# A macaron block with top-2 experts: gathers ahead of all scatters, residual sums started ahead of the expert loop

## The chip, the core and the metric

The kernel runs on one core of one Trainium2 chip. The metric is the device time of one execution in microseconds; lower is better. A core has five engines that work side by side and signal each other by semaphores: TensorE (PE in the profile, its weight loads PEld), VectorE (DVE), ScalarE (ACT), GpSimd (POOL) and SyncE (SP). Here SyncE issues the plain DMA transfers and GpSimd the indirect ones (gathers and scatters of rows by a table of row numbers).

## The reference, cut to what matters

x has 2048 rows of 128 numbers. A mixture of experts stands ahead of an attention with a running sum, and the same mixture of experts stands behind it.

```python
x = x + 0.5 * _L0_ffn_ref(_layernorm(x), Wg, W1, b1, W2, b2)
x = x + _L0_attn_ref(_layernorm(x), ...)           # linear attention, running sums over all rows
x = x + 0.5 * _L0_ffn_ref(_layernorm(x), Wg, W1, b1, W2, b2)

def _L0_ffn_ref(x, Wg, W1, b1, W2, b2):            # 8 experts, 2 for each row
    top_w, top_i = top_k(x @ Wg, 2)
    w_per_expert = ...softmax(top_w) at top_i, 0 elsewhere
    results = 0
    for i in range(8):
        h = gelu(x @ W1[i] + b1[i])                # 128 -> 512
        results = results + w_per_expert[..., i:i+1] * (h @ W2[i] + b2[i])
    return results
```

## The kernel before

Rows are held as 16 tiles of 128 rows (`NT`). The mixture of experts runs as stage f = 0 ahead of the attention and f = 1 behind it, with the same code. It computes only the two chosen experts of each row: the 4096 pairs of a row and an expert are sorted by expert into 32 tiles of 128 pairs (`NL`). Since a tile can hold pairs of two experts, 39 work items (`NS`) go through the loop, one item being a tile and an expert.

A stage has these parts. `gate` and `route` compute the gate, the sorting and the table of rows (`src_row`, `pair_row`). Then the gathers bring, tile by tile, the normalized rows from HBM (`xn_rows`) into `xg`, which is the same memory as `y_back` (L405, in `ffn_moves` on GpSimd). In `experts(f)` on TensorE, step i transposes the gathered tile i + 2 (`transposed_rows`, L1092), forms the first product of item i + 1 (`hidden`, L1074) and the second product of item i - 1 (`output`, L1083). Between them ScalarE copies the transposed tile (L535), clears the tile's place for its result (L536) and applies the gelu (L543); VectorE adds the bias (L828) and adds the item's result into that place (L840, which counts `y_sb`). SyncE streams the weights of each item (256 KB) from HBM. The scatters write a finished tile back to HBM by the pair's row (L413); scatter i waits until item i + 7 is done, because tile i is then complete. When all 32 scatters have landed, SyncE loads the results back in row order (L334, eight transfers of 256 KB), `mix` on TensorE multiplies the first expert's rows by their weight (L1137), and VectorE adds the second expert's (L879).

The sum of x and the weighted b2 is started on TensorE by `mix_start` (L1112: one product with b2 for four tiles; L1115: x of these tiles through the unit matrix). It runs once inside the loop, between steps 1 and 2, for the first four tiles, and three times behind the loop. `w_allT` holds the transposed weights that the b2 product needs; its transposition (L1120) goes into bank 1 of the accumulators.

On GpSimd, `ffn_moves` issues 19 gathers, then a scatter and a gather in turn, then the rest of the scatters (`lag = 18`). A gather also waits until the transposition of the tile five places earlier has been done (`GATHERS = 6` semaphores in a ring). `keep_warm(n)` (L978) puts n matmuls on zeros in places where TensorE has nothing to do; the document calls them fillers. 8 of them (`WARM_EXPERTS`) stand ahead of the loop.

Of the kernel before, what the change touches and what calls it, by code (L numbers as in the profile page):

```python
# [26 lines left out]
P = 128  # L27
RING = 3


def at_least(eng, sem, value):

    if isinstance(value, int) and value <= 0:
        return
    eng.wait_ge(sem, value)


def macaron_kernel(nc, x_d, Wa, ba, Wg, W1b, W2, b2, out_d):
# [15 lines left out]
    WARM_COUNTS, WARM_HOTS, WARM_INVERSE, WARM_EXPERTS, WARM_PREFIX = 8, 4, 4, 8, 8  # L54
# [4 lines left out]
    GATHERS = 6  # L59
# [3 lines left out]
    assert D == P and NS % RING == 0 and GATHERS % RING == 0 and WEIGHTS % RING == 0 and T & (T - 1) == 0  # L63

    with ExitStack() as ctx:
# [3 lines left out]
        def sem(name):  # L69
            return ctx.enter_context(nc.semaphore(name))  # L70
# [170 lines left out]
        gathered = [sem(f"gathered{r}") for r in range(GATHERS)]  # L241
# [19 lines left out]
        w_allT_bank = banks[:, 1, 0:P]  # L261
# [82 lines left out]
        def _(pool):  # L344
# [52 lines left out]
            def ffn_moves(f):  # L397
                pool.wait_ge(xn_stored, 16 * NC * (f + 1))
                pool.wait_ge(table_ready, f + 1)

                lag = 18
                for n in range(NL + lag):
                    if n < NL:
                        at_least(pool, xg_ps, NL * f + n - GATHERS + 1)
                        g.indirect_dma_start(  # L405
                            out=xg[:, n, :], out_offset=None, in_=xn_rows[f][:, :],
                            in_offset=bass.IndirectOffsetOnAxis(ap=src_row[:, n:n + 1], axis=0),
                        ).then_inc(gathered[n % GATHERS], 16)
                    i = n - lag
                    if i >= 0:  # L410

                        pool.wait_ge(y_sb, NS * f + i + E)
                        g.indirect_dma_start(  # L413
                            out=y_rows[f][:, :],
                            out_offset=bass.IndirectOffsetOnAxis(ap=pair_row[:, i:i + 1], axis=0),
                            in_=xg[:, i, :], in_offset=None,
                        ).then_inc(scattered, 16)
# [553 lines left out]
        def _(pe):  # L971
# [74 lines left out]
            def experts(f):  # L1046
                base = NS * f
                pe.wait_ge(table_ready, f + 1)
                keep_warm(WARM_EXPERTS)
# [37 lines left out]
                def transposed_rows(n):  # L1087

                    r = n % GATHERS
                    pe.wait_ge(gathered[r], 16 * (n // GATHERS + 1 + uses(r, GATHERS, NL) * f))  # L1090
                    at_least(pe, xg_sb, NL * f + n)
                    pe.transpose(xg_bank, xg[:, n, :], ident[:, :]).then_inc(xg_ps, 1)  # L1092
# [13 lines left out]
                transposed_rows(0)  # L1106
                hidden(0)
                transposed_rows(1)

                def mix_start(c):  # L1110

                    mm(mix_bank(c), w_allT[:, :], b2_blk[:, c * CH:(c + 1) * CH, :].rearrange("p t n -> p (t n)"),  # L1112
                       start=True, stop=False, skip_group_check=True)
                    for t in range(c * CH, (c + 1) * CH):
                        mm(mix_bank(c)[:, (t % CH) * P:(t % CH + 1) * P], ident[:, :], x[:, t, :],  # L1115
                           start=False, stop=False, skip_group_check=True)
# [5 lines left out]
                if f == 0:  # L1122
                    pe.wait_ge(b2_blk_ready, 1)
                pe.wait_ge(w_allT_sb, f + 1)
                mix_start(0)
                for i in range(2, NS):
                    step(i)
                output(NS - 1, (NS - 1) % RING)

                for c in range(1, NC):  # L1130
                    mix_start(c)
                pe.wait_ge(diag_ready, NT * (f + 1))

# [140 lines left out]
```

## Time and profile before

| | before |
|---|---|
| median of 3 runs | 337.77 us (335.14 to 341.23) |
| the profiled execution's own time | 336.08 us |
| its span | 334.3 us |
| TensorE busy (PE) | 291.0 us, 87% of the span |
| VectorE busy | 219.9 us, 66% |
| ScalarE busy | 148.1 us, 44% |
| GpSimd busy | 191.8 us, 57% |

A row of the timeline gives the start and the duration in us, engine, line, operation, what it writes and reads, how many instructions were merged (x8), and in brackets the idle time ahead of it with what ended that time. "issue" there means that nothing the profile shows was waited for. A matmul of 32-bit numbers counts as two instructions. Where a row names banks, an accumulator bank is written or read.

### The profile page before, as it was taken

Reading aid. Unit: us, or ns where it says so; the run is one execution under the profiler, and the core shown is the slowest. Engines: PE = TensorE matmul, PEld = TensorE weight load, DVE = VectorE, ACT = ScalarE, POOL = GpSimd, SP = SyncE. Lnnn points to the kernel's source line nnn. Section 1 sums busy time; section 2 is a strip of 40 time slices with the busy share of each in tenths; the row PEclk is TensorE's granted clock in tenths of the full one; section 3 lists DMA queues with packets and bytes.
Section 4 is the critical chain, followed back from the end, with each engine's and each line's share of the span. In section 5 each row is a group of like instructions: output and inputs, shape, how many; then the busy total and the mean of one; then the engine's idle time right before and its main releaser. Section 6 shows DMA issues by size and latency. Waiting matters only on the chain.

```text
span 334.3 us, 7879 instructions
## 1 busy us (share of the span) xinstructions
PE 291.0 (87%) x2043; PEld 245.2 (73%) x2048; DVE 219.9 (66%) x601; ACT 148.1 (44%) x451; POOL 191.8 (57%) x243
## 2 busy tenths in 40 slices
PE   0986899999989985889999998586799999989955
PEld 0953489999989965566677676343599999979844
DVE  5989745555544515689999999999545555545413
ACT  1307447675544320343455555175556665533200
POOL 6040575577777741376578777332764777777700
PEclk9999699999999996799999999957999999999997
DMA  7730576677666127000000000021866676654166
GB/s 212 201 129 2 163 202 175 172 200 182 197 191 175 56 69 224 0 0 2 1 0 3 0 3 1 32 94 47 240 169 185 183 186 199 185 160 136 57 179 205
DMA packets 24629, 40.27 MB, mean 120 GB/s; under 512 B 4113, under 2 KB 8337, under 8 KB 24594
## 3 DMA queue, kind: packets, MB, share of 16 engines
q1 hardware_dynamic: 20498, 31.43, 33.3%
q0 software_dynamic: 4096, 8.40, 8.5%
q8 instruction: 19, 0.31, 0.4%
q14 instruction: 16, 0.13, 0.1%
HBM read 32.48 MB, written 7.34 MB: 119 GB/s over the span
## 4 chain that ended last, share of the span: by engine, by line
PE 52%; DVE 16%; DMA 11%; POOL 8%; issue 7%; ACT 4%; POOLq 0%; SPq 0%; DVEq 0%; ACTq 0%
PE banks L1074 17%; PE banks L1083 16%; DMA y_back<-xn_rows,src_row 5%; POOL y_rows L413 4%; PE banks L1197 4%; DVE local L929 3%; DVE prod L925 3%; DMA y_back<-y_rows 3%; POOL y_back L405 2%; PE banks L1092 2%; PE banks L995 2%; PE banks L1173 2%; DVE beats L687 2%; PE banks L1137 2%; DMA y_rows<-y_back,pair_row 1%
## 5 line engine op out<-in xcount | busy, mean ns | idle before, releaser
L405 POOL DMA_INDIRECT y_back<-xn_rows,src_row x64 | 61.7, 963 | 51.9 <-issue 25.1
L1074 PE MATMUL banks<-rows_sb,w1b 128*128 x624 | 83.2, 277 | 1.1 <-ACT rows_sb L535 0.5
L828 DVE TENSOR_TENSOR h_pre<-banks,w1b 128x512 f32<-128x512 f32 x78 | 54.0, 692 | 45.5 <-PE banks L1074 35.0
L1083 PE MATMUL banks<-w,h_act 128*128 x624 | 81.8, 275 | 0.0
L1074 PEld LDWEIGHTS banks<-rows_sb,w1b 128*128 128x128 f32 x624 | 75.8, 192 | 2.0 <-issue 1.6
L1083 PEld LDWEIGHTS banks<-w,h_act 128*128 128x128 f32 x624 | 75.6, 192 | 0.0
L413 POOL DMA_INDIRECT y_rows<-y_back,pair_row x64 | 62.6, 978 | 19.5 <-issue 15.2
L543 ACT ACTIVATE h_act<-h_pre 128x512 f32<-128x512 f32 x78 | 48.5, 622 | 20.0 <-DVE h_pre L828 20.0
L840 DVE SCALAR_TENSOR_TENSOR y_back<-banks,own_item,y_back 128x128 f32 x78 | 27.4, 351 | 30.8 <-PE banks L1083 27.9
L436 POOL TENSOR_TENSOR kv<-qk,vx 128x1024 f32<-128x1024 f32 x16 | 31.5, 1969 | 18.2 <-DVE qk L865 18.2
L535 ACT COPY rows_sb<-banks 128x128 f32<-128x128 f32 x64 | 17.0, 265 | 53.5 <-PE banks L1092 53.5
L1197 PE MATMUL banks<-kv,tri 128*128 128x384 f32 x64 | 24.8, 511 | 1.8 <-POOL kv L436 1.8
L925 DVE TENSOR_TENSOR prod<-banks,qk 128x1152 f32<-128x1152 f32 x16 | 21.6, 1351 | 2.5 <-PE banks L1201 1.9
L1092 PE MATMUL banks<-ident,y_back 128*128 128x128 f32 x64 | 17.9, 279 | 5.4 <-DMA y_back<-xn_rows,src_row 5.4
L879 DVE SCALAR_TENSOR_TENSOR x<-y_back,half_w,banks 128x128 f32<-128x128 f32 x32 | 8.9, 342 | 20.7 <-DMA y_back<-y_rows 17.4
L929 DVE TENSOR_REDUCE local<-prod 128x144 f32<-128x1152 f32 x16 | 21.7, 1353 | 0.6
L978 PE MATMUL banks<-blank 128*128 128x512 bf16 x51 | 19.7, 553 | 0.9 <-issue 0.9
L536 ACT ACTIVATE y_back<-ident 128x128 f32<-128x128 f32 x64 | 20.0, 313 | 0.0
L1137 PE MATMUL banks<-y_back,diag 128*128 128x128 f32 x64 | 12.5, 372 | 8.3 <-DMA y_back<-y_rows 8.3
L1137 PEld LDWEIGHTS banks<-y_back,diag 128*128 128x128 f32 x64 | 11.8, 279 | 9.6 <-issue 5.8
L1197 PEld LDWEIGHTS banks<-kv,tri 128*128 128x128 f32 x64 | 10.9, 189 | 9.0 <-POOL kv L436 4.4
L978 PEld LDWEIGHTS banks<-blank 128*128 128x128 bf16 x56 | 7.3, 135 | 11.3 <-issue 9.6
(203 smaller groups left out, 436.0 us busy)
## 6 DMA issues: line engine op xcount, KB each, us to landing
w1b<-in_W1b SPq DMA_DIRECT2D x78, 258.0 KB
y_back<-y_rows SPq DMA_DIRECT2D x16, 256.0 KB, 5.7
xn_rows<-rows_sb SPq DMA_DIRECT2D x8, 256.0 KB, 2.5
x<-in_L_attn_x SPq DMA_DIRECT2D x4, 256.0 KB, 3.7
y_back<-xn_rows,src_row POOLq DMA_INDIRECT x64, 3.4
y_rows<-y_back,pair_row POOLq DMA_INDIRECT x64
out<-x SPq DMA_DIRECT2D x4, 256.0 KB, 2.3
w_attn<-in_W_attn SPq DMA_DIRECT2D x1, 256.0 KB
```

The lines of the kernel that those rows point to most:

```text
L405: g.indirect_dma_start(out=xg[:, n, :], out_offset=None, in_=xn_rows[f][:, :], in_offset=bass.IndirectOffsetOnAxis(ap=src_row[:, n:n + 1], ...
L413: g.indirect_dma_start(out=y_rows[f][:, :], out_offset=bass.IndirectOffsetOnAxis(ap=pair_row[:, i:i + 1], axis=0), in_=xg[:, i, :], in_off ...
L436: g.tensor_tensor(o4, k4, v4, ALU.mult).then_inc(kv_sb, 1)
L543: s.activation(h_act[:, r, :], h_pre[:, r, :], ACT.Gelu_apprx_tanh).then_inc(h_gelu, 1)
L828: v.tensor_tensor(h_pre[:, r, :].rearrange("p (c n) -> p c n", c=FC), h_bank(r).rearrange("p (c n) -> p c n", c=FC), w1b[:, q, DF:DF + FC] ...
L840: v.scalar_tensor_tensor(out=total, in0=y_bank(r), scalar=own_item[:, bass.ds(i, 1)], in1=total, op0=ALU.mult, op1=ALU.add).then_inc(y_sb, 1)
L925: v.tensor_tensor(prod[:, :].rearrange("p (b e n) -> p b e n", b=3, n=P), prefix_bank.rearrange("p b (e n) -> p b e n", n=P), q4, ALU.mult ...
L929: v.tensor_reduce(local[:, :, :].rearrange("p e h -> p (e h)"), prod[:, :].rearrange("p (g d) -> p g d", d=DH), AX.X, ALU.add).then_inc(lo ...
L1074: last = mm(h_bank(r)[:, c * P:(c + 1) * P], w1b[:, q, c * P:(c + 1) * P], xgT[:, bass.ds(at[i][0], P)], start=True, stop=True)
L1083: last = mm(y_bank(r), h_act[:, r, c * P:(c + 1) * P], w2[:, bass.ds(col + c * P, P)], start=(c == 0), stop=(c == FC - 1))
L1137: last = mm(mix_bank(c)[:, (t % CH) * P:(t % CH + 1) * P], diag[:, t, :], y_back[:, 0, t, :], start=False, stop=True, skip_group_check=True)
L1197: mm(prefix_bank[:, b, :], tri[:, :], kv[:, r, b * n:(b + 1) * n, :].rearrange("p e n -> p (e n)"), start=True, stop=True)
```

## The change

GpSimd issues all 32 gathers, then all 32 scatters. Each gather has a semaphore of its own, and the gathers no longer wait for transpositions. On TensorE `mix_start` is split into `mix_x` and `mix_b2`: x of the first four tiles goes into bank 1 ahead of the loop, the b2 product of these tiles comes behind the loop, and for the other tiles x now comes ahead of b2. `w_allT` is transposed into bank 7 instead, and TensorE waits for its copy ahead of step 3. The fillers ahead of the loop go from 8 to 6; one is added ahead of `hidden(0)`, two behind it, and four behind the loop's last sums, after VectorE's last L840.

```diff
-    WARM_COUNTS, WARM_HOTS, WARM_INVERSE, WARM_EXPERTS, WARM_PREFIX = 8, 4, 4, 8, 8
+    WARM_COUNTS, WARM_HOTS, WARM_INVERSE, WARM_EXPERTS, WARM_PREFIX = 8, 4, 4, 6, 8
+    WARM_FIRST, WARM_MIX = 2, 4
...
-        gathered = [sem(f"gathered{r}") for r in range(GATHERS)]
+        gathered = [sem(f"gathered{n}") for n in range(NL)]
...
-        w_allT_bank = banks[:, 1, 0:P]
+        w_allT_bank = banks[:, 7, 0:P]
...
-                lag = 18
-                for n in range(NL + lag):
-                    if n < NL:
-                        at_least(pool, xg_ps, NL * f + n - GATHERS + 1)
-                        g.indirect_dma_start(... src_row ...).then_inc(gathered[n % GATHERS], 16)
-                    i = n - lag
-                    if i >= 0:
-
-                        pool.wait_ge(y_sb, NS * f + i + E)
-                        g.indirect_dma_start(... pair_row ...).then_inc(scattered, 16)
+                for n in range(NL):
+                    g.indirect_dma_start(... src_row ...).then_inc(gathered[n], 16)
+                for i in range(NL):
+
+                    pool.wait_ge(y_sb, NS * f + i + E)
+                    g.indirect_dma_start(... pair_row ...).then_inc(scattered, 16)
...
                 pe.wait_ge(table_ready, f + 1)
+                mix_x(0)
                 keep_warm(WARM_EXPERTS)
...
-                    r = n % GATHERS
-                    pe.wait_ge(gathered[r], 16 * (n // GATHERS + 1 + uses(r, GATHERS, NL) * f))
+                    pe.wait_ge(gathered[n], 16 * (f + 1))
...
                 transposed_rows(0)
+                keep_warm(1)
                 hidden(0)
+                keep_warm(WARM_FIRST)
                 transposed_rows(1)
...
                 step(1)
+                step(2)
+                pe.wait_ge(w_allT_sb, f + 1)
+                for i in range(3, NS):
+                    step(i)
+                output(NS - 1, (NS - 1) % RING)
+
                 if f == 0:
                     pe.wait_ge(b2_blk_ready, 1)
-                pe.wait_ge(w_allT_sb, f + 1)
-                mix_start(0)
-                for i in range(2, NS):
-                    step(i)
-                output(NS - 1, (NS - 1) % RING)
-
+                mix_b2(0)
                 for c in range(1, NC):
-                    mix_start(c)
+                    mix_x(c)
+                    mix_b2(c)
+                pe.wait_ge(y_sb, base + NS)
+                keep_warm(WARM_MIX)
                 pe.wait_ge(diag_ready, NT * (f + 1))
```

On GpSimd, in stage f = 0, the program before goes on from its constants as follows (`y_back<-xn_rows` is a gather, `y_rows<-y_back` a scatter; the pairs go on to the 32nd gather).

```order
L392 MEMSET state 128x144
L394 TENSOR_TENSOR b_blk<-b_rep,tile_mask 128x2048
L405 DMA y_back<-xn_rows,src_row 128x128 x19
L413 DMA y_rows<-y_back,pair_row 4096x128
L405 DMA y_back<-xn_rows,src_row 128x128
L413 DMA y_rows<-y_back,pair_row 4096x128
L405 DMA y_back<-xn_rows,src_row 128x128
L413 DMA y_rows<-y_back,pair_row 4096x128
```

In the change the same place reads so.

```order
L392 MEMSET state 128x144
L394 TENSOR_TENSOR b_blk<-b_rep,tile_mask 128x2048
L402 DMA y_back<-xn_rows,src_row 128x128 x32
L409 DMA y_rows<-y_back,pair_row 4096x128 x32
L419 TENSOR_TENSOR rstd<-var,minus_half 128x4
```

The first scatter moved from behind the 19th gather to behind the 32nd, and no gather stands behind a scatter any more.

On TensorE, from the last product of `route` to the first expert products, the program before has (L978 is a filler, `blank` its zeros).

```order
L1041 MATMUL banks<-hi_val,lo_hot 128x64 x32
L978 MATMUL banks<-blank 128x512 x12
L1058 TENSOR_LOAD place
L1092 MATMUL banks<-ident,y_back 128x128
L1074 ISA
L1074 MATMUL banks<-rows_sb,w1b 128x128 x4
L1092 MATMUL banks<-ident,y_back 128x128 x2
L1074 ISA
L1074 MATMUL banks<-rows_sb,w1b 128x128 x4
```

The change has there (the filler is L974, the transposition L1088, x into the accumulators L1131).

```order
L1037 MATMUL banks<-hi_val,lo_hot 128x64 x32
L974 MATMUL banks<-blank 128x512 x4
L1131 MATMUL banks<-x,ident 128x128 x4
L974 MATMUL banks<-blank 128x512 x6
L1055 TENSOR_LOAD place
L1088 MATMUL banks<-ident,y_back 128x128
L974 MATMUL banks<-blank 128x512
L1071 ISA
L1071 MATMUL banks<-rows_sb,w1b 128x128 x4
L974 MATMUL banks<-blank 128x512 x2
L1088 MATMUL banks<-ident,y_back 128x128 x2
L1071 ISA
```

x of four tiles came in ahead of the first transposition, and fillers stand on both sides of the first `hidden`.

Behind the last `output` of stage f = 0 the program before has, up to the first mix products (L1137) and the attention's first products (`b_blk` is b2_blk).

```order
L1112 MATMUL banks<-b_blk,w_allT 128x512
L1115 MATMUL banks<-x,ident 128x128 x4
L1112 MATMUL banks<-b_blk,w_allT 128x512
L1115 MATMUL banks<-x,ident 128x128 x4
L1112 MATMUL banks<-b_blk,w_allT 128x512
L1115 MATMUL banks<-x,ident 128x128 x4
L1137 MATMUL banks<-y_back,diag 128x128 x12
L1165 MATMUL banks<-ident,xa 128x128
```

The change has there.

```order
L1136 MATMUL banks<-b_blk,w_allT 128x512
L1131 MATMUL banks<-x,ident 128x128 x4
L1136 MATMUL banks<-b_blk,w_allT 128x512
L1131 MATMUL banks<-x,ident 128x128 x4
L1136 MATMUL banks<-b_blk,w_allT 128x512
L1131 MATMUL banks<-x,ident 128x128 x4
L1136 MATMUL banks<-b_blk,w_allT 128x512
L974 MATMUL banks<-blank 128x512 x4
L1142 MATMUL banks<-y_back,diag 128x128 x12
L1170 MATMUL banks<-ident,xa 128x128
```

One b2 product more stands there, and four fillers ahead of the mix products.

## Rows read from the trace of the kernel before

**Rows 1.** Page, part 4: the chain that ended last, shares by line.

```profile
PE banks L1074 17%; PE banks L1083 16%; DMA y_back<-xn_rows,src_row 5%; POOL y_rows L413 4%; PE banks L1197 4%; DVE local L929 3%; DVE prod L925 3%; DMA y_back<-y_rows 3%; POOL y_back L405 2%; PE banks L1092 2%; PE banks L995 2%; PE banks L1173 2%; DVE beats L687 2%; PE banks L1137 2%; DMA y_rows<-y_back,pair_row 1%
```

**Rows 2.** Timeline, VectorE L840 at the end of the first loop (start, us, ...).

```profile
95.24 0.35 DVE L840 SCALAR_TENSOR_TENSOR y_back<-banks,own_item,y_back 128x128 f32 x1 [0.32 <-PE banks L1083]
97.13 0.35 DVE L840 SCALAR_TENSOR_TENSOR y_back<-banks,own_item,y_back 128x128 f32 x1 [0.32 <-PE banks L1083]
...
102.86 0.35 DVE L840 SCALAR_TENSOR_TENSOR y_back<-banks,own_item,y_back 128x128 f32 x1 [0.32 <-PE banks L1083]
...
118.50 0.35 DVE L840 SCALAR_TENSOR_TENSOR y_back<-banks,own_item,y_back 128x128 f32 x1 [1.01 <-PE banks L1083]
119.41 0.35 DVE L840 SCALAR_TENSOR_TENSOR y_back<-banks,own_item,y_back 128x128 f32 x1 [0.56 <-DVE y_back L840]
```

**Rows 3.** Timeline, VectorE L840 at the end of the second loop.

```profile
293.51 0.35 DVE L840 SCALAR_TENSOR_TENSOR y_back<-banks,own_item,y_back 128x128 f32 x1 [0.48 <-PE banks L1083]
...
299.23 0.35 DVE L840 SCALAR_TENSOR_TENSOR y_back<-banks,own_item,y_back 128x128 f32 x1 [0.32 <-PE banks L1083]
...
314.39 0.35 DVE L840 SCALAR_TENSOR_TENSOR y_back<-banks,own_item,y_back 128x128 f32 x1 [0.54 <-PE banks L1083]
315.29 0.35 DVE L840 SCALAR_TENSOR_TENSOR y_back<-banks,own_item,y_back 128x128 f32 x1 [0.54 <-PE banks L1083]
```

**Rows 4.** Timeline, TensorE's transposition of the last gathered tile, first loop.

```profile
100.46 0.33 PE L1092 MATMUL banks<-ident,y_back 128*128 128x128 f32 x1 [0.71 <-DMA y_back<-xn_rows,src_row]
```

**Rows 5.** Timeline, GpSimd's gathers (L405) and scatters (L413), first loop.

```profile
50.09 0.94 POOL L405 DMA_INDIRECT y_back<-xn_rows,src_row  x1 [0.30 <-issue]
...
64.48 1.01 POOL L413 DMA_INDIRECT y_rows<-y_back,pair_row  x1 [0.30 <-issue]
...
67.07 0.99 POOL L413 DMA_INDIRECT y_rows<-y_back,pair_row  x1 [0.30 <-issue]
...
97.85 0.99 POOL L413 DMA_INDIRECT y_rows<-y_back,pair_row  x1 [0.31 <-DVE y_back L840]
...
120.80 0.97 POOL L413 DMA_INDIRECT y_rows<-y_back,pair_row  x1 [0.30 <-issue]
```

**Rows 6.** Timeline, GpSimd's gathers and scatters, second loop.

```profile
235.86 1.24 POOL L405 DMA_INDIRECT y_back<-xn_rows,src_row  x1 [0.30 <-issue]
...
244.89 0.94 POOL L405 DMA_INDIRECT y_back<-xn_rows,src_row  x1 [0.31 <-issue]
...
317.06 0.97 POOL L413 DMA_INDIRECT y_rows<-y_back,pair_row  x1 [0.30 <-issue]
```

**Rows 7.** Timeline, TensorE from mix_start(0) to the next transposition, first loop.

```profile
45.77 1.02 PE L1112 MATMUL banks<-b_blk,w_allT 128*128 128x512 f32 x2
...
47.52 0.27 PE L1092 MATMUL banks<-ident,y_back 128*128 128x128 f32 x1
```

**Rows 8.** Timeline, TensorE: fillers, and the third transposition of each loop.

```profile
34.40 2.75 PE L978 MATMUL banks<-blank 128*128 128x512 bf16 x6
...
42.47 0.30 PE L1092 MATMUL banks<-ident,y_back 128*128 128x128 f32 x1 [0.45 <-DMA y_back<-xn_rows,src_row]
...
238.71 0.33 PE L1092 MATMUL banks<-ident,y_back 128*128 128x128 f32 x1 [1.03 <-DMA y_back<-xn_rows,src_row]
```

**Rows 9.** Timeline, TensorE and VectorE behind the loops: mix, sums, fillers.

```profile
126.76 1.13 PE L1137 MATMUL banks<-y_back,diag 128*128 128x128 f32 x8 [2.72 <-DMA y_back<-y_rows]
128.51 1.12 DVE L879 SCALAR_TENSOR_TENSOR x<-y_back,half_w,banks 128x128 f32<-128x128 f32 x4 [8.75 <-DMA y_back<-y_rows]
129.30 3.78 PE L1137 MATMUL banks<-y_back,diag 128*128 128x128 f32 x16 [1.41 <-DMA y_back<-y_rows]
...
139.67 1.67 PE L978 MATMUL banks<-blank 128*128 128x512 bf16 x7
...
322.52 1.13 PE L1137 MATMUL banks<-y_back,diag 128*128 128x128 f32 x8 [2.11 <-DMA y_back<-y_rows]
```

**Rows 10.** Busy time by stretch; the seventh entry (0.50) is the granted clock.

```profile
128.00:129.00 1.00, 0.00 (x0) 0.00 (x0) 0.49 (x2) 0.00 (x0) 0.00 (x0) 0.50 1.02 377
```

More of the change, by code:

```diff
@@ L58, in macaron_kernel @@
     ACT_HOTS = ((18, 25), (25, 32))
-    GATHERS = 6
     WEIGHTS = 6
@@ L62, in macaron_kernel @@
     ITEM_STEPS = 21
-    assert D == P and NS % RING == 0 and GATHERS % RING == 0 and WEIGHTS % RING == 0 and T & (T - 1) == 0
+    assert D == P and NS % RING == 0 and WEIGHTS % RING == 0 and T & (T - 1) == 0
     with ExitStack() as ctx:
@@ L399, in ffn_moves @@
                 pool.wait_ge(table_ready, f + 1)
-                lag = 18
-                for n in range(NL + lag):
-                    if n < NL:
-                        at_least(pool, xg_ps, NL * f + n - GATHERS + 1)
[L405 to L408, printed above, removed]
-                    i = n - lag
-                    if i >= 0:
-                        pool.wait_ge(y_sb, NS * f + i + E)
[L413 to L417, printed above, removed]
+                for n in range(NL):
+                    g.indirect_dma_start(
+                        out=xg[:, n, :], out_offset=None, in_=xn_rows[f][:, :],
+                        in_offset=bass.IndirectOffsetOnAxis(ap=src_row[:, n:n + 1], axis=0),
+                    ).then_inc(gathered[n], 16)
+                for i in range(NL):
+                    pool.wait_ge(y_sb, NS * f + i + E)
+                    g.indirect_dma_start(
+                        out=y_rows[f][:, :],
+                        out_offset=bass.IndirectOffsetOnAxis(ap=pair_row[:, i:i + 1], axis=0),
+                        in_=xg[:, i, :], in_offset=None,
+                    ).then_inc(scattered, 16)
             def reciprocal_root(k):
@@ L1106, in experts @@
                 transposed_rows(0)
+                keep_warm(1)
                 hidden(0)
+                keep_warm(WARM_FIRST)
                 transposed_rows(1)
[L1110 to L1116, printed above, removed]
                 step(0)
@@ L1121, in experts, with mix_x, mix_b2 @@
                 step(1)
+                step(2)
[3 more added lines that the diff above has]
+                output(NS - 1, (NS - 1) % RING)
                 if f == 0:
                     pe.wait_ge(b2_blk_ready, 1)
-                pe.wait_ge(w_allT_sb, f + 1)
-                mix_start(0)
-                for i in range(2, NS):
-                    step(i)
-                output(NS - 1, (NS - 1) % RING)
+                mix_b2(0)
                 for c in range(1, NC):
-                    mix_start(c)
+                    mix_x(c)
+                    mix_b2(c)
+                pe.wait_ge(y_sb, base + NS)
+                keep_warm(WARM_MIX)
                 pe.wait_ge(diag_ready, NT * (f + 1))
+            def mix_x(c):
+                for t in range(c * CH, (c + 1) * CH):
+                    mm(mix_bank(c)[:, (t % CH) * P:(t % CH + 1) * P], ident[:, :], x[:, t, :],
+                       start=(t == c * CH), stop=False, skip_group_check=True)
+            def mix_b2(c):
+                mm(mix_bank(c), w_allT[:, :], b2_blk[:, c * CH:(c + 1) * CH, :].rearrange("p t n -> p (t n)"),
+                   start=False, stop=False, skip_group_check=True)
             def mix(f, c):
```

## The prediction

> **What bounds the kernel now.** I read four views, in this order. The page's chain of waits comes first: its two largest entries are TensorE's two expert products, L1074 with 17% and L1083 with 16% of the span, and right behind them stand the gathers, the scatters and the loads that bring the expert rows in and out [rows 1]. So the two expert loops (about 40 to 120 us and 236 to 316 us) carry the time, and the question is where TensorE waits in them and what follows their last product.
>
> The timeline of VectorE gives the pace of the loop, since each step ends in one L840. In the regular part a step takes 97.13 - 95.24 = 1.89 us. The next two steps together take 102.86 - 97.13 = 5.73 us instead of 3.78, so 1.95 us are lost there [rows 2]. In the second loop the same two steps take 299.23 - 293.51 = 5.72 us, 1.94 us too many [rows 3]. TensorE's timeline names the cause: the transposition of the last gathered tile at 100.46 was released by its gather, not by other work [rows 4].
>
> The timeline of GpSimd shows why that gather is late. At the start gathers go out every 0.94 + 0.30 us (the twelfth starts at 50.09). From 64.48 on, gathers and scatters alternate, and a pair takes 67.07 - 64.48 = 2.59 us, while TensorE eats a tile each 1.89 us. So the lead shrinks until the last two gathers are late. Behind them, 19 scatters go out back to back, from 97.85 to 120.80, (120.80 - 97.85)/18 = 1.275 us apart [rows 5]. The last expert row was ready at 119.41 + 0.35 = 119.76 [rows 2], so the last scatter is 1.04 us behind the data. In the second loop it starts at 317.06 and the data stood at 315.29 + 0.35 = 315.64: 1.42 us [rows 3, 6]. GpSimd is thus late twice: for TensorE at the end of the gathers, and for the scatters at the end of the loop.
>
> Last, between the loops' last product and the end of their stage, TensorE idles 2.72 us (second loop 2.11) until the first scattered rows are loaded back [rows 9], and the granted clock then stands at 0.50, that is 1.2 of 2.4 GHz [rows 10].
>
> **The change, part by part.** *Mix products out of the loop.* Before, mix_start(0) stands between step 1 and step 2: one b2 product from 45.77, then x, until the next transposition at 47.52. That is 1.75 us in each loop in which TensorE does nothing else [rows 7]. Now x of four tiles comes ahead of the loop, where TensorE waits for the table's first gather and burns fillers, and the b2 product comes behind the last output, where TensorE idles anyway. Gain: 1.75 us per loop.
>
> *Gathers first.* The wait on xg_ps falls away, and no scatter stands between gathers. The gather of a tile is then issued every 1.25 us at most, faster than TensorE's 1.89, so the lead grows instead of shrinking. The losses of 1.95 and 1.94 us go.
>
> *Fillers at the start.* Ahead of the loop two fillers go (8 to 6) and x comes; three fillers are new, one ahead of hidden(0) and two behind it. A filler costs 2.75/6 = 0.46 us at the lower clock [rows 8] and 1.67/7 = 0.24 at the higher [rows 9]. The one ahead of hidden(0) lies in the wait for ScalarE's copy. The two behind it cost 0.48, and in the first loop the third transposition waits 0.45 for its gather all the same; but the fillers also push the second tile's copy, which frees the one bank that the third tile needs. From below this costs 0; from above 0.48 plus x at the lower clock less two fillers (1.75 - 0.92 = 0.83), 1.3 us. I take 0.35 in the first loop. In the second the same transposition waits 1.03 us for its gather [rows 8]; I take 0.
>
> *When the last product comes.* First loop: 1.75 + 1.95 - 0.35 = 3.35 us earlier, so the last but one is ready at 118.50 + 0.35 - 3.35 = 115.50 and the last at 116.41 [rows 2]. Second loop: 1.75 + 1.94 = 3.69 earlier: 314.74 - 3.69 = 311.05, and 311.95 [rows 3].
>
> *When the scatters can go.* A scatter now queues behind all 32 gathers. Twelfth gather at 50.09, 20 more at 1.25: the last starts at 75.1 and ends 0.97 later; the first scatter follows at 76.4 where it stood at 64.48 before. That delay costs nothing as such, since only the last scatter is waited for: 31 periods of 1.275 bring it to 115.9, were data never missing. The data say: the last but one not before 115.5, so the last 1.27 later, at 116.8. Against 120.80 [rows 5] that is **4.0 us**. Second loop: the eleventh gather stands at 244.89, 21 more end at 272.1, the last scatter could start at 272.4 + 39.5 = 311.9; the data put it at 311.05 + 0.05 + 1.27 = 312.4. Against 317.06 [rows 6] that is **4.7 us**. GpSimd alone would be 0.9 and 0.5 us ahead of the data, so a TensorE that gains more than that beyond my sum wins nothing further.
>
> *Fillers at the end, b2 behind the loop.* TensorE's work after the last output grows by the b2 product (about half of 1.75, 0.9) and four fillers (0.95 at the higher clock). In the first loop its gap of 2.72 shrinks by these and by the 0.65 that the loads come earlier than TensorE does: 0.2 us remain. In the second, 2.11 - 0.9 - 0.95 - 1.0 is 0.7 below zero: the first mix product starts 0.7 late. VectorE's reading of it waits for the load of the second half too: it starts at 128.51, 0.62 after that product's end at 127.89 [rows 9]. So I count 0; the bounds are 0 and 0.7 per loop.
>
> *The clock behind the loops.* At 126.76, 8 mix matmuls take 1.13 us (0.141 each); at 129.30, at the lower level, 16 take 3.78 (0.236 each) [rows 9, 10]. If the filled gap kept the higher level, 16 would take 2.26, 1.5 us less per loop at most; the loads and VectorE's sums run beside them, so half of that is likelier. If the level falls at another place, some product that ran fast runs slow, with the same price. Bounds: -1.5 to +0.8 per loop. I take 0, because even with the filled gap TensorE waits between mix products for loads.
>
> The Trainium skill ("TensorE: Matmul & The Clock Gate", Part 1: The HAM clock gate) says that the slow level is the default and that sustained activity releases it. The trace agrees: 0.50 stands behind the idle stretch. By that rule alone the fillers would pay, which is rival 1.
>
> **Sum.** 4.0 + 4.7 = 8.7 us off the profiled execution's 336.08: **327.4 us** (span 334.3 to 325.6). That execution is 1.7 us below the median of the three runs shown, 337.77, so a middle run of the change may as well stand near 329; the top of the range takes that in.
>
> **The rivals.** *1. The clock holds behind the loops*, 0.75 us per loop as above, 1.5 at most: 325.9 (324.4). For it: the gap is filled to 0.2 us. Against it: the waits between mix products remain, as TensorE's wait for the load at 129.30 [rows 9].
>
> *2. The start fillers stand on the path* in both loops, 1.3 us each instead of 0.35 in one: 2.2 us less gain, 329.6. For it: with the scatters waiting for data, each microsecond of TensorE's start shows at the end. Against it: the gather waits of 0.45 and 1.03 us [rows 8].
>
> *3. GpSimd's pace breaks (the other side).* From the twelfth gather 52 starts follow to the last scatter; at (120.80 - 50.09)/52 = 1.36 us apart the last scatter stands where it stood, and beyond that the kernel is slower: at 1.40, 2.1 us per loop, 340.3. A milder 1.31 gives 118.2 and a time of about 331. For it: 64 in a row are not in the trace, and one gather at 235.86 took 1.24 + 0.30 us [rows 6]. Against it: 19 scatters in a row keep 1.275 while VectorE runs its loop [rows 5].
>
> The Trainium skill ("SBUF — State Buffer", Who interferes with whom) says that VectorE in a two-port mode locks GpSimd out, and descriptor writing with it. In this trace the gathers of the loop keep 0.94 to 0.97 us beside VectorE, so the rule's condition does not show there.
>
> **How the numbers follow.** As forecast 0.60, rival 1 0.18, rival 2 0.12, rival 3 0.10. The range from 323.5 to 331.0 holds the forecast with its own 325.5 to 329.5, rivals 1 and 2 and the 1.7 us of the median; rival 3 is mostly left out. Two per cent, about what a measurement here can tell from no change, is 331.0 and 344.5: faster 0.84 (the forecast, rival 1, most of rival 2), within 0.14, slower 0.02 (rival 3 above 1.44 us).
>
> **What would show it.** Right: 32 gathers 1.25 us apart, no TensorE wait on a gather after the start, L840 at 1.89 us from the second step on, the first scatter near 76, the last near 116.8 with VectorE as its releaser. Wrong: scatters back to back to the end and the last later than 117.5 (rival 3), a third transposition or hidden(0) later than before (rival 2), or a granted clock above 0.50 through the mix products (rival 1).

## The result, and the profile after

The change takes 327.23 us (median of 10 runs, 326.26 to 328.79) where the kernel before, on the same chip, takes 336.62 us (10 runs, 334.17 to 341.23). The ratio is 0.973, with a 95% interval of 0.970 to 0.977: 9 us less. The ratios and intervals here and below leave out the few executions that fell in a slower state; the medians and ranges hold all of them.

| | before | change |
|---|---|---|
| median | 336.62 us | 327.23 us |
| the profiled execution's own time | 336.08 us | 328.31 us |
| its span | 334.3 us | 326.6 us |
| TensorE busy (PE) | 291.0 us, 87% of the span | 289.9 us, 89% |
| GpSimd busy | 191.8 us, 57% | 190.6 us, 58% |

The spans differ by 7.7 us, the medians by 9.4, because the profiled execution of the change is 1.1 us above its own median and that of before 0.5 below. The accounts below are of the spans.

Line numbers shift with the edit: gathers L405 to L402, scatters L413 to L409, the bank's sum L840 to L836, the last sums L879 to L875, the products L1074 and L1083 to L1071 and L1080, the transposition L1092 to L1088, the mix L1112, L1115 and L1137 to L1136, L1131 and L1142.

The page of the change, part 4: the chain that ended last, by line.

```profile
PE banks L1071 21%; PE banks L1080 20%; PE banks L1202 4%; DMA y_back<-y_rows 4%; DVE prod L921 3%; DVE local L925 3%; ACT off L515 3%; PE banks L1088 2%; DMA y_back<-xn_rows,src_row 2%; PE banks L991 2%; PE banks L1178 2%; DVE beats L683 2%; POOL kv L432 1%; DMA y_rows<-y_back,pair_row 1%; PE banks L983 1%
```

The two expert products went from 17% and 16% of the chain [rows 1] to 21% and 20%. The gathers (DMA y_back<-xn_rows,src_row) fell from 5% to 2%, and the scatters' own line on GpSimd, 4% before, is no longer among the entries. The chain now runs through the work that has to be done and less through the moves.

GpSimd's timeline of the change: start, duration, line, operation, and in brackets the idle time before it with its releaser. First loop above, second below.

```profile
36.60 1.16 POOL L402 DMA_INDIRECT y_back<-xn_rows,src_row  x1 [12.93 <-DVE src_row L774]
...
75.53 0.94 POOL L402 DMA_INDIRECT y_back<-xn_rows,src_row  x1 [0.30 <-issue]
76.77 1.00 POOL L409 DMA_INDIRECT y_rows<-y_back,pair_row  x1 [0.30 <-issue]
...
113.07 0.96 POOL L409 DMA_INDIRECT y_rows<-y_back,pair_row  x1 [0.82 <-DVE y_back L836]
114.86 0.97 POOL L409 DMA_INDIRECT y_rows<-y_back,pair_row  x1 [0.82 <-DVE y_back L836]
...
117.41 0.97 POOL L409 DMA_INDIRECT y_rows<-y_back,pair_row  x1 [0.30 <-issue]
...
229.40 1.06 POOL L402 DMA_INDIRECT y_back<-xn_rows,src_row  x1 [11.43 <-DVE src_row L774]
...
305.81 0.97 POOL L409 DMA_INDIRECT y_rows<-y_back,pair_row  x1 [0.66 <-DVE y_back L836]
307.60 0.96 POOL L409 DMA_INDIRECT y_rows<-y_back,pair_row  x1 [0.82 <-DVE y_back L836]
...
310.14 0.96 POOL L409 DMA_INDIRECT y_rows<-y_back,pair_row  x1 [0.30 <-issue]
```

The 32 gathers take (75.53 - 36.60)/31 = 1.256 us each, and the first scatter follows at 76.77, the last at 117.41 where it stood at 120.80 [rows 5], and at 310.14 in the second loop, where it stood at 317.06 [rows 6]. The brackets tell who is late: 0.30 is GpSimd's own gap between two moves, 0.82 is that gap and 0.52 of waiting for data. The third-last scatter waits for data; the last two go out on GpSimd's own period, but for 0.02 us.

VectorE's and TensorE's sides of it, two timelines of the change. VectorE first: two steps in the regular part, the last three outputs of the first loop, the first sum behind the loop, and the third-last output and the last one of the second loop.

```profile
96.17 0.35 DVE L836 SCALAR_TENSOR_TENSOR y_back<-banks,own_item,y_back 128x128 f32 x1 [0.32 <-PE banks L1080]
98.07 0.35 DVE L836 SCALAR_TENSOR_TENSOR y_back<-banks,own_item,y_back 128x128 f32 x1 [0.32 <-PE banks L1080]
...
114.23 0.35 DVE L836 SCALAR_TENSOR_TENSOR y_back<-banks,own_item,y_back 128x128 f32 x1 [0.30 <-PE banks L1080]
115.51 0.35 DVE L836 SCALAR_TENSOR_TENSOR y_back<-banks,own_item,y_back 128x128 f32 x1 [0.93 <-PE banks L1080]
116.38 0.35 DVE L836 SCALAR_TENSOR_TENSOR y_back<-banks,own_item,y_back 128x128 f32 x1 [0.52 <-PE banks L1080]
125.79 1.12 DVE L875 SCALAR_TENSOR_TENSOR x<-y_back,half_w,banks 128x128 f32<-128x128 f32 x4 [9.06 <-DMA y_back<-y_rows]
...
306.97 0.35 DVE L836 SCALAR_TENSOR_TENSOR y_back<-banks,own_item,y_back 128x128 f32 x1 [0.30 <-PE banks L1080]
308.76 0.35 DVE L836 SCALAR_TENSOR_TENSOR y_back<-banks,own_item,y_back 128x128 f32 x1 [0.54 <-PE banks L1080]
```

TensorE: the third and the fifth transposition of the first loop, the fifth of the second, and mix products behind the loops.

```profile
43.37 0.33 PE L1088 MATMUL banks<-ident,y_back 128*128 128x128 f32 x1 [0.48 <-DMA y_back<-xn_rows,src_row]
...
46.56 0.27 PE L1088 MATMUL banks<-ident,y_back 128*128 128x128 f32 x1
...
126.47 1.16 PE L1142 MATMUL banks<-y_back,diag 128*128 128x128 f32 x8 [2.29 <-DMA y_back<-y_rows]
...
239.29 0.27 PE L1088 MATMUL banks<-ident,y_back 128*128 128x128 f32 x1
...
321.49 1.16 PE L1142 MATMUL banks<-y_back,diag 128*128 128x128 f32 x8 [0.17 <-DMA y_back<-y_rows]
```

The regular step is 98.07 - 96.17 = 1.90 us, as before [rows 2], but it now holds to the end: no transposition behind the third waits for a gather, where before the last ones did [rows 4]. The group of all 64 transpositions on the page, with busy time, mean ns and the idle time ahead of them, has 0.9 us of waiting for gathers in both loops together:

```profile
L1088 PE MATMUL banks<-ident,y_back 128*128 128x128 f32 x64 | 17.7, 277 | 1.4 <-DMA y_back<-xn_rows,src_row 0.9
```

Measured from each loop's first gather, the two traces can be laid over each other. The four rows of before that this needs and that were not shown are the first gathers and the third-last outputs (timelines of GpSimd and VectorE):

```profile
36.13 1.16 POOL L405 DMA_INDIRECT y_back<-xn_rows,src_row  x1 [12.71 <-DVE src_row L778]
...
231.99 1.06 POOL L405 DMA_INDIRECT y_back<-xn_rows,src_row  x1 [11.34 <-issue]
```

```profile
117.13 0.35 DVE L840 SCALAR_TENSOR_TENSOR y_back<-banks,own_item,y_back 128x128 f32 x1 [0.30 <-PE banks L1083]
...
313.50 0.35 DVE L840 SCALAR_TENSOR_TENSOR y_back<-banks,own_item,y_back 128x128 f32 x1 [0.30 <-PE banks L1083]
```

| stretch, us | before | change | gain | forecast |
|---|---|---|---|---|
| start of the span to first gather, first loop | 36.13 | 36.60 | -0.47 | 0 |
| first gather to last scatter, first loop | 84.67 | 80.81 | 3.86 | 4.0 |
| last scatter to first sum (L879, L875) | 7.71 | 8.38 | -0.67 | 0 |
| that sum to first gather, second loop | 103.48 | 103.61 | -0.13 | 0 |
| first gather to last scatter, second loop | 85.07 | 80.74 | 4.33 | 4.7 |
| last scatter to end of the span | 17.24 | 16.46 | 0.78 | 0 |
| sum | 334.30 | 326.60 | 7.70 | 8.7 |

Each number is a difference of two starts shown here or in [rows 2, 3, 5, 6, 9], so 120.80 - 36.13 = 84.67. The two loops give 8.19 us, everything outside them -0.49.

### The profile page after: what moved, and what is told of

Read it like the earlier page. It is cut to its first block, busy times and chain, and to the rows that moved or that the text cites. A ratio compares the mean times of both kernels' runs of the same rounds, so it can differ in the third digit from the quotient of the medians.

```text
span 326.6 us, 7896 instructions
## 1 busy us (share of the span) xinstructions
PE 289.9 (89%) x2051; PEld 244.1 (75%) x2058; DVE 220.7 (68%) x601; ACT 148.1 (45%) x451; POOL 190.6 (58%) x243
## 4 chain that ended last, share of the span: by engine, by line
PE 61%; DVE 17%; DMA 8%; ACT 4%; issue 4%; POOL 4%; SPq 1%; DVEq 0%; POOLq 0%; ACTq 0%
PE banks L1071 21%; PE banks L1080 20%; PE banks L1202 4%; DMA y_back<-y_rows 4%; DVE prod L921 3%; DVE local L925 3%; ACT off L515 3%; PE banks L1088 2%; DMA y_back<-xn_rows,src_row 2%; PE banks L991 2%; PE banks L1178 2%; DVE beats L683 2%; POOL kv L432 1%; DMA y_rows<-y_back,pair_row 1%; PE banks L983 1%
## 5 line engine op out<-in xcount | busy, mean ns | idle before, releaser
L402 POOL DMA_INDIRECT y_back<-xn_rows,src_row x64 | 61.0, 953 | 43.3 <-DVE src_row L774 24.4
L1071 PE MATMUL banks<-rows_sb,w1b 128*128 x624 | 82.9, 276 | 0.6 <-ACT rows_sb L531 0.3
L1080 PE MATMUL banks<-w,h_act 128*128 x624 | 81.8, 275 | 0.0
L1071 PEld LDWEIGHTS banks<-rows_sb,w1b 128*128 128x128 f32 x624 | 75.8, 192 | 1.6 <-issue 1.4
L1080 PEld LDWEIGHTS banks<-w,h_act 128*128 128x128 f32 x624 | 75.7, 192 | 0.0
L409 POOL DMA_INDIRECT y_rows<-y_back,pair_row x64 | 62.1, 970 | 21.5 <-issue 15.6
L836 DVE SCALAR_TENSOR_TENSOR y_back<-banks,own_item,y_back 128x128 f32 x78 | 27.4, 351 | 30.6 <-PE banks L1080 29.4
L875 DVE SCALAR_TENSOR_TENSOR x<-y_back,half_w,banks 128x128 f32<-128x128 f32 x32 | 9.0, 342 | 19.7 <-DMA y_back<-y_rows 18.1
L974 PE MATMUL banks<-blank 128*128 128x512 bf16 x59 | 21.1, 504 | 0.8 <-issue 0.7
L1088 PE MATMUL banks<-ident,y_back 128*128 128x128 f32 x64 | 17.7, 277 | 1.4 <-DMA y_back<-xn_rows,src_row 0.9
L974 PEld LDWEIGHTS banks<-blank 128*128 128x128 bf16 x66 | 8.0, 125 | 10.5 <-issue 7.9
L587 ACT ACTIVATE neg<-banks 128x256 f32<-128x256 f32 x16 | 6.1, 383 | 19.9 <-PE banks L1178 19.9
L1142 PE MATMUL banks<-y_back,diag 128*128 128x128 f32 x64 | 10.4, 312 | 5.1 <-DMA y_back<-y_rows 5.1
```

Source lines behind the costliest of these rows:

```text
L402: g.indirect_dma_start(out=xg[:, n, :], out_offset=None, in_=xn_rows[f][:, :], in_offset=bass.IndirectOffsetOnAxis(ap=src_row[:, n:n + 1], ...
L409: g.indirect_dma_start(out=y_rows[f][:, :], out_offset=bass.IndirectOffsetOnAxis(ap=pair_row[:, i:i + 1], axis=0), in_=xg[:, i, :], in_off ...
L836: v.scalar_tensor_tensor(out=total, in0=y_bank(r), scalar=own_item[:, bass.ds(i, 1)], in1=total, op0=ALU.mult, op1=ALU.add).then_inc(y_sb, 1)
L974: mm(banks[:, bank, :], blank[:, 0:P], blank[:, :], start=True, stop=True)
L1071: last = mm(h_bank(r)[:, c * P:(c + 1) * P], w1b[:, q, c * P:(c + 1) * P], xgT[:, bass.ds(at[i][0], P)], start=True, stop=True)
L1080: last = mm(y_bank(r), h_act[:, r, c * P:(c + 1) * P], w2[:, bass.ds(col + c * P, P)], start=(c == 0), stop=(c == FC - 1))
```

## The experiments

Each row below gives the median of its runs and its ratio to the kernel before, which ran beside it on the same chip (median 336.50 us in the first four, 337.52 in the last three).

### Gathers first, and nothing else

On the kernel before; every tile gets a semaphore of its own, so that the wait on `xg_ps` goes:

```diff
-for n in range(NL + lag):
-    if n < NL:
-        at_least(pool, xg_ps, NL * f + n - GATHERS + 1)
-        gather(n)
-    i = n - lag
-    if i >= 0:
-        pool.wait_ge(y_sb, NS * f + i + E)
-        scatter(i)
+for n in range(NL):
+    gather(n)
+for i in range(NL):
+    pool.wait_ge(y_sb, NS * f + i + E)
+    scatter(i)
```

> The kernel before with one part of the change: all 32 gathers ahead of all scatters; mix_start and the fillers as before. The forecast's working: TensorE no longer waits for the last two gathers (1.95 and 1.94 us), so the last but one expert row is ready at 118.85 - 1.95 = 116.9 and 314.74 - 1.94 = 312.8, the last scatters start at 118.2 and 314.1 instead of 120.80 and 317.06: 2.6 + 2.9 = 5.5 us less than before, a ratio near 0.984. The first scatter starts near 76. Rival: GpSimd's issuing, not TensorE, sets the end; then this part alone already gives what GpSimd's train allows, last scatters at 115.9 and 311.9, 10 us less, a ratio near 0.970.

330.09 us, ratio 0.981 (0.976 to 0.985). GpSimd's timeline of this kernel (first gather, a scatter near the end, the last one; then the second loop's first gather and last scatter):

```profile
36.11 1.16 POOL L402 DMA_INDIRECT y_back<-xn_rows,src_row  x1 [13.57 <-DVE src_row L774]
...
115.75 0.96 POOL L409 DMA_INDIRECT y_rows<-y_back,pair_row  x1 [0.82 <-DVE y_back L836]
...
118.31 0.97 POOL L409 DMA_INDIRECT y_rows<-y_back,pair_row  x1 [0.30 <-issue]
...
228.91 1.06 POOL L402 DMA_INDIRECT y_back<-xn_rows,src_row  x1 [11.35 <-DVE src_row L774]
...
311.27 0.97 POOL L409 DMA_INDIRECT y_rows<-y_back,pair_row  x1 [0.30 <-issue]
```

From first gather to last scatter it takes 118.31 - 36.11 = 82.20 us and 311.27 - 228.91 = 82.36, a gain of 2.47 and 2.71 on before, where 2.6 and 2.9 were expected; the rival, GpSimd's issuing alone with 10 us less, is out. The new order alone brings about two thirds of the change, not all of it: with the mix products left in the loop the outputs come later, and the third-last scatter, at 115.75, waits 0.52 for its output (0.82 with the gap), where before the last 19 scatters went out back to back [rows 5].

### The mix products out, and nothing else

The change with the old interleaved moves and the ring of six gathers put back, and without its new fillers; ahead of the loop stand its six fillers, two fewer than before:

```diff
+mix_x(0)                  # ahead of the loop
 ...
-mix_start(0)              # between step 1 and step 2
 ...
+mix_b2(0)                 # behind the loop, then x and b2 of the other three
-WARM_EXPERTS = 8
+WARM_EXPERTS = 6
```

> The change without its GpSimd part and without the new fillers: gathers and scatters in turn as before, mix_x(0) ahead of the loop with 6 fillers, mix_b2(0) behind it. By the forecast's view GpSimd's gathers 13 to 19 wait for TensorE, so they come 1.75 us earlier when TensorE does, and with them the whole train of pairs; the wait on the last two gathers stays. 1.75 us per stage, 3.5 us in all, a ratio near 0.990. Rival: the train of pairs is GpSimd's own and does not move, TensorE only waits 1.75 us longer for the last two gathers: nothing gained, ratio 1.00.

332.02 us, ratio 0.988 (0.983 to 0.994). The rival, that GpSimd hides this edit, is out. Its traced execution, though, was one of two among six well above the rest (334.93 us; four lie between 331.71 and 332.11). GpSimd's timeline of the traced one shows in which loop:

```profile
36.35 1.16 POOL L406 DMA_INDIRECT y_back<-xn_rows,src_row  x1 [12.69 <-DVE src_row L779]
...
120.85 0.97 POOL L414 DMA_INDIRECT y_rows<-y_back,pair_row  x1 [0.30 <-issue]
...
231.85 1.06 POOL L406 DMA_INDIRECT y_back<-xn_rows,src_row  x1 [11.41 <-issue]
...
315.26 0.97 POOL L414 DMA_INDIRECT y_rows<-y_back,pair_row  x1 [0.30 <-issue]
```

The second loop gains 85.07 - 83.41 = 1.66 us, close to the 1.75 forecast for the edit. The first gains 84.67 - 84.50 = 0.17. What took the rest is in TensorE's timeline and its granted clock (the seventh entry of a stretch) at the start of that loop:

```profile
36.52 1.46 PE L979 MATMUL banks<-blank 128*128 128x512 bf16 x6
...
40.36 0.33 PE L1094 MATMUL banks<-ident,y_back 128*128 128x128 f32 x1 [2.38 <-DMA y_back<-xn_rows,src_row]
...
43.47 2.05 PE L1076 MATMUL banks<-rows_sb,w1b 128*128 x8
```

```profile
44.00:45.00 1.00, 1.00 (x7) 1.00 (x6) 0.00 (x0) 0.70 (x2) 0.92 (x1) 0.50 0.38 134
```

The six fillers ran at 1.46/6 = 0.24 us each, at the higher clock, and were done early; before, they took 2.75/6 = 0.46 [rows 8]. TensorE then idled 2.38 us, and the clock stood at 0.50 a few microseconds into the loop. Eight matmuls of the first product took 2.05 us there. So in this execution of this kernel the start lost what the edit had gained; that the clock did it is read from the rows, not shown by an experiment of its own.

### The change without its new fillers

```diff
 hidden(0)
-keep_warm(1)              # ahead of hidden(0)
-keep_warm(WARM_FIRST)     # behind it
 ...
-pe.wait_ge(y_sb, base + NS)
-keep_warm(WARM_MIX)       # behind the loop
```

> The change without its new fillers (the one ahead of hidden(0), the two behind it, the four behind the last sums); 6 stay ahead of the loop. As forecast: the start fillers cost 0.35 us in the first loop and the rest nothing, so 0.35 us faster than the change, a ratio near 0.972. Rival 1, the fillers hold the clock behind the loops: 0.75 to 1.5 us per stage slower than the change, a ratio of 0.977 to 0.982, and the granted clock at 0.50 through the mix products of both stages.

327.49 us, ratio 0.973 (0.969 to 0.977), the change's own ratio. The seven new fillers of a stage bring nothing that these runs resolve. Two stretches behind its first loop have this granted clock:

```profile
127.00:128.00 1.00, 0.66 (x6) 0.47 (x5) 0.93 (x6) 0.00 (x0) 0.32 (x1) 1.00 0.62 236
...
130.00:131.00 1.00, 0.64 (x2) 0.35 (x3) 0.97 (x5) 0.37 (x2) 0.00 (x0) 0.50 0.00 0
```

The clock is at its higher level among the first 24 mix products here without a filler near them, and then falls. With the fillers it falls no later: this run is at 0.50 at 130.00, 13.0 us behind its last scatter (116.97), the change at 129.00, 11.6 us behind its own (its row stands with the loads from two queues).

### A late GpSimd

If GpSimd is only just ahead of TensorE, as forecast (0.9 and 0.5 us), then holding it up for longer than that must cost the rest. One clearing of 128 x 3072 elements stands between the gathers and the scatters of each stage:

```diff
 for n in range(NL):
     gather(n)
+g.memset(idle[:, :], 0.0)
 for i in range(NL):
```

> The change with one more instruction on GpSimd in each stage, a clearing of 3072 numbers per partition (about 3 us by the rows of the other clearings) between the last gather and the first scatter. It measures how far GpSimd runs ahead of the data. The profile of the change has GpSimd's scatters idle for data by 1.1 us in the first loop and 0.9 in the second; beyond that the delay shows in full: 3.05 - 1.1 + 3.05 - 0.9 = 4.1 us slower than the change, a ratio near 0.985. If TensorE alone set the end it would cost nothing (0.973), if GpSimd alone did, 6.1 us (0.991).

329.90 us, ratio 0.979 (0.974 to 0.984). GpSimd's timeline of this kernel (first gather, the clearing, the first and the last scatter; then the second loop's first gather and last scatter):

```profile
36.14 1.16 POOL L403 DMA_INDIRECT y_back<-xn_rows,src_row  x1 [12.93 <-DVE src_row L776]
...
76.01 2.68 POOL L407 MEMSET idle<- 128x3072 f32 x1
78.86 1.02 POOL L411 DMA_INDIRECT y_rows<-y_back,pair_row  x1 [0.17 <-issue]
...
118.39 0.97 POOL L411 DMA_INDIRECT y_rows<-y_back,pair_row  x1 [0.30 <-issue]
...
231.37 1.06 POOL L403 DMA_INDIRECT y_back<-xn_rows,src_row  x1 [11.52 <-DVE src_row L776]
...
313.80 0.96 POOL L411 DMA_INDIRECT y_rows<-y_back,pair_row  x1 [0.30 <-issue]
```

The clearing was cheaper than its plan: the first scatter starts 78.86 - 76.01 - 0.30 = 2.55 us later than it would have. In the change GpSimd idles for data 0.06 + 0.52 + 0.52 + 0.02 = 1.1 us among the scatters of the first loop and 0.36 + 0.52 = 0.9 in the second. What the delay must cost is then 2.55 - 1.1 + 2.55 - 0.9 = 3.1 us, a ratio of 0.982, which the interval holds. All of the delay on the path (5.1 us, 0.988) is outside it, and none of it (0.973) just outside. The trace says it loop by loop: from first gather to last scatter it takes 118.39 - 36.14 = 82.25 us and 313.80 - 231.37 = 82.43, which is 1.44 and 1.69 us more than the change, where 2.55 - 1.1 = 1.45 and 2.55 - 0.9 = 1.65 were due, and its last scatters go out without a wait for data. So GpSimd's lead at the end is about a microsecond per loop.

### The change again, and without the fillers at the start

The change itself, as the control of these three runs:

> The change itself once more, as the yardstick for the two beside it on the same chip: a ratio near 0.973.

326.45 us, ratio 0.968 (0.962 to 0.974).

Without the three fillers around `hidden(0)`:

```diff
-keep_warm(1)
 hidden(0)
-keep_warm(WARM_FIRST)
```

> The change without the three fillers around hidden(0); the four at the end stay. As forecast: 0.35 us faster than the change. Rival, from the profile of mix_out, where TensorE idled 2.38 us ahead of its first transposition and the first products behind it ran at the lower clock (L1076 at 43.47: 2.05 us for 8 instead of 1.15): without them part of the executions start the loop at the lower clock, 2 to 3 us slower each, the median 0 to 1.5 us slower than the change.

326.93 us, ratio 0.972 (0.966 to 0.978). The two can't be told apart, and the 0.35 us at stake is below what these intervals resolve. That the fillers cost more than about a microsecond is not borne out; less stays open. The rival, a start at the lower clock, did not come in the traced execution: TensorE idled 1.36 us ahead of its first transposition, and eight matmuls of the first product took 1.15 us. The times alone don't exclude its 0 to 1.5 us.

### The loads back from two queues

What is left behind the last scatter is the loads back. In the change SyncE issues eight of them, and a second engine might halve that:

```diff
-for k in range(TOPK):
-    sp.dma_start(y_back[:, k, ...], back_rows[k, ...])     # SyncE, both halves
+sp.dma_start(y_back[:, 0, ...], back_rows[0, ...])         # SyncE, first half
 ...
+act.wait_ge(scattered, 16 * NL * (f + 1))                  # ScalarE, end of ffn(f)
+s.dma_start(y_back[:, 1, ...], back_rows[1, ...])
```

> The change with the loads back issued from two engines: SyncE loads the first half of each group of tiles, ScalarE the second. In the profile of the change SyncE's eight issues take 4.2 us (L334), and the second stage's chain runs through them. If the issue sets the loads' end, the last load lands up to 2 us earlier and the first load that VectorE waits for 0.4: about 0.4 us in the first stage, 1 to 2 in the second, 1.4 to 2.4 us faster than the change, a ratio of 0.966 to 0.969. Rival: the DMA engines set it (2 MB at the 400 GB/s that the profile shows take 5.2 us of the 6.3 they take now): 0.5 us or less, a ratio near 0.972.

327.79 us, ratio 0.972 (0.966 to 0.977): no gain on the control. From the chains of waits, the last load that TensorE waits for, from its issue on (start, us, what), in the change and then in this kernel:

```profile
315.65 5.80 DMA y_back<-y_rows
```

```profile
313.32 8.08 DMA y_back<-y_rows
```

and this kernel's last scatter in GpSimd's timeline:

```profile
309.74 0.97 POOL L408 DMA_INDIRECT y_rows<-y_back,pair_row  x1 [0.30 <-issue]
```

From the last scatter on, that load goes out 315.65 - 310.14 = 5.51 us later in the change and 313.32 - 309.74 = 3.58 here, 1.9 us earlier; it has landed after 11.31 us in the change (315.65 + 5.80) and after 11.66 here. The shorter issue came back as a longer transfer, though SyncE's part of the issuing was halved: four loads where the change's queue shows eight (SyncE's timeline of the change, first stage):

```profile
119.67 4.21 SPq L334 DMA_DIRECT2D y_back<-y_rows  x8
```

While the loads of the second stage run, the change's DMA engines are busy for 0.92 or more of each microsecond from 315 to 321 us; they move 199 to 324 GB/s up to 318 us and about 400 behind it. Two stretches of the change, one of each stage, the first behind its loads (the seventh entry is the granted clock, the last two are the DMA engines' busy share and GB/s):

```profile
129.00:130.00 1.00, 0.39 (x2) 0.09 (x1) 0.88 (x4) 0.00 (x0) 0.97 (x1) 0.50 0.02 6
...
319.00:320.00 1.00, 0.97 (x8) 0.78 (x7) 0.27 (x2) 0.00 (x0) 0.00 (x0) 1.00 1.05 402
```

The Trainium skill ("SBUF — State Buffer", section "Can I just issue two DMAs to hit both halves?") says that all DMAs of a kernel land on the same 16 engines and that issuing from several engines doesn't help. The trace agrees: 1.9 us earlier at the issue were 0.35 later at the landing.

## Why the prediction was right, and where a term was off

The forecast was 327.4 us, from 8.7 us of gain; measured were 327.23 us and a ratio worth 0.0269 x 336.62 = 9.1 us. The spans show 7.70. That the median lies within 0.2 us of the forecast is in part luck: the sum was worked on the traced executions, and that of the change took 328.31 us, 0.9 more than forecast. Its terms, one by one:

- **Mix products out of the loop, and gathers first: right.** From the first gather to the last product (that of 116.38 and 308.76, with 0.35 us each), the loops gain 83.63 - 80.13 = 3.50 us and 83.65 - 79.71 = 3.94, where 3.35 and 3.69 stood. Each part alone had its share: 2.47 and 2.71 us to the last scatter with the gathers first, 1.66 us in the second loop with the mix out. By ratios the parts are 1.9% and 1.2%, together 3.1%, and the whole is 2.7%, within the intervals. The mix alone gained 0.17 us in one traced first loop, for the fall of the clock shown there; the whole change's first loop did not lose that.
- **GpSimd's pace: right.** The forecast had the first scatter at 76.4 and the last at 116.8; they stand at 76.77 and 117.41, of which 0.47 is the later start of the loop. The pace of 1.25 and 1.275 us held over 64 moves in a row, so rival 3 did not come.
- **The last scatter, "the last but one not before 115.5, so the last 1.27 later": mis-sized.** This step took one scatter period behind the last-but-one output. But the last outputs come 1.28 and 0.87 us apart while the scatters are 1.275 apart, so the last two scatters wait for GpSimd, not for VectorE as the prediction's sign of being right had it, and the last is two periods behind the third-last. That output was ready at 114.23 + 0.35 = 114.58, its scatter started 0.28 later, and 2 x 1.275 more give 117.41, the row above. Worked from the third-last output of before, 117.13 + 0.35 - 3.35 + 0.28 + 2.55 = 116.96 and 313.50 + 0.35 - 3.69 + 0.28 + 2.55 = 312.99: gains of 3.84 and 4.07 instead of 4.0 and 4.7. The third-last output itself came 3.37 and 3.94 us earlier after the first gather than in before, 0.02 and 0.25 more than forecast; with these the gains are 3.86 and 4.32, and measured are 3.86 and 4.33.
- **The hand-over behind the loops, counted 0: off in both directions.** The first lost 0.67 us. The loss is in the loads back: VectorE's first sum follows SyncE's first issue by 125.79 - 119.67 = 6.12 us, and in before by 128.51 - 123.05 = 5.46 (SyncE's row below). The change's second trace has 6.27 us there and the run with the clearing 6.16, the two runs without the start fillers 5.31 and 5.33; behind the second loop no such order shows, and why the loads landed later was not tried. The second gained 0.78, of which 0.68 lie ahead of the end of the mix products: from the last scatter to that end before took 325.68 + 4.57 - 317.06 = 13.19 us and the change 321.49 + 1.16 - 310.14 = 12.51. The two rows of before (SyncE's loads back in the first stage, TensorE's last mix products in the second):

```profile
123.05 3.99 SPq L334 DMA_DIRECT2D y_back<-y_rows  x8
```

```profile
325.68 4.57 PE L1137 MATMUL banks<-y_back,diag 128*128 128x128 f32 x24 [2.02 <-DMA y_back<-y_rows]
```

- **The clock behind the loops (rival 1): half came, and not by the fillers.** Behind the first loop the granted clock of the change falls to 0.50 as before (129:130 above, [rows 10]), only later: the second eight mix products, at 126.47, still take 1.16 us. Behind the second it stays at 1.00: the mix products go in eights of 1.16 us (0.145 each), with TensorE waiting for a load ahead of each, while in before 24 took 4.57 (0.19 each). That is where the 0.68 us went, near the rival's 0.75 in one stage of two; three other traces with 1.00 among these products have 11.94, 12.86 and 12.95 us for the 12.51. The fillers are not what holds the level. The run without them held it no shorter behind its first loop and through its mix products behind the second, and is as fast. The run without the start fillers, which keeps the four ahead of the mix products, lost it behind its second loop (TensorE's timeline of that run):

```profile
316.00 4.57 PE L1140 MATMUL banks<-y_back,diag 128*128 128x128 f32 x24 [0.92 <-DMA y_back<-y_rows]
```

Nor is it the length of the gaps alone. TensorE idled 1.10 and 0.92 us ahead of that fall and 2.29 us ahead of the fall in the change's first stage, but 1.85 us behind the second loop of the run without new fillers, where the level held. What decides it stays open. Rival 1 rested on the Trainium skill's rule ("TensorE: Matmul & The Clock Gate", Part 1: The HAM clock gate) that sustained activity lifts the slow default. The change's first stage agrees so far as 0.50 stands behind its 2.29 us of idling, but no run here was faster for the fillers.

- **The fillers' 0.35 us at the start (rival 2): its size in one pair of traces, not in the time.** The fifth transposition is the first behind the place where the mix products stood. In the first loop it came 47.52 - 36.13 = 11.39 us after the first gather [rows 7] and comes 46.56 - 36.60 = 9.96 after it in the change: 1.43 us gained where 1.75 - 0.35 = 1.40 stood. In the second loop 11.75 became 239.29 - 229.40 = 9.89, a gain of 1.86 for 1.75 (TensorE's timeline of before):

```profile
243.74 0.27 PE L1092 MATMUL banks<-ident,y_back 128*128 128x128 f32 x1
```

Other traces spread as far: 10.00 and 10.26 us in the change's second one, 9.51 and 10.49 without the new fillers, 9.92 and 10.20 without the start fillers. Over both loops that is 19.85 and 20.26 with the start fillers, 20.00 and 20.12 without them. The third transposition, the sign named for rival 2, did come later in the first loop, 43.37 - 36.60 = 6.77 us after the first gather instead of 6.34. The profile names its gather as the releaser, but ScalarE's copy of the second tile, which the fillers push back, ended at 43.19, only 0.18 ahead of it; in the second loop, where the copy is named, that distance is 0.14. So the fillers account for nearly all of the 0.43 there. Taking the three fillers out did not show in the time.

In sum, the last scatters were forecast 0.8 us too early (8.7 less 3.84 and 4.07) and TensorE's gain 0.3 too small, so the loops gave 8.19 us and not 8.7. The other 0.5 us of the span is the later starts (0.47 and 0.13) less the hand-overs' net gain (0.11). The medians, with 9.4 us between them, lie on the other side of the forecast; the last few tenths can't be told from the spread of the runs.

## What to carry to other kernels

When a queue of moves follows a loop, its end is not the last product plus one period: run the comparison backwards from the last output, and where the last outputs come closer together than the queue's period, count as many periods as there are such outputs. An engine that serves a loop at both ends (here gathers and scatters of 1.25 us each against a step of 1.89) should do first what others wait for; the writes can be late, since only the last is waited for, but its lead was a microsecond here, and a delay beyond it came back in full. Filling idle time of TensorE to hold its clock is worth a run with the fillers taken out: here taking them out cost nothing, and the level behind the loops held and fell with and without them.

## What had not been expected of the hardware

Fillers that run faster can leave a longer gap behind them: with six fillers at the higher clock (1.46 us) TensorE idled 2.38 us ahead of the first transposition, and the loop's first steps then ran at 0.50, with 2.05 us for eight matmuls. With the same six fillers at 1.46 us and a gap of 1.36, in the run without the start fillers, the loop started at 1.00. And indirect DMAs keep their pace over a long row: 64 in a stage, 32 reads and 32 writes, with 0.94 to 1.00 us for nearly every one and 0.30 us between, beside VectorE's loop.
